# Causal mask of an attention stage as operand rows instead of separate mask matmuls

## The diff under test

The mask is made of 43 further rows of both operands (rows 78 to 120). Row r of the key operand holds a power of two at the positions of group r (three neighbouring positions) and a large one at all later groups; row r of the query operand holds a negative power of two at the positions of group r and zero elsewhere. Their product is hugely negative where the key lies behind the query and negligible or zero elsewhere. So a diagonal block is one matmul of 121 rows. The wide matmul that used to cover it is cut into a plain part of the columns before (or behind) the block, with 75 or 78 rows, and the diagonal block; where the unit is the block alone, there is no plain part. The mask rows are constant: they are loaded once into each of the three buffers, 43 rows of 8 KB a side, for the first buffer when the stage starts, for the second after its first parts are stored, for the third after the first row maxima. The diagonal block of a max unit now reads the three rows of the negated maximum too, so these are loaded with zeros in each step, one DMA more (`LOADS` goes from 5 to 6 transfers). The identity and the two triangles on GpSimd and the waits for them are gone.

```diff
+MASK_GROUP = 3
+MASK_ROWS = -(-P // MASK_GROUP)
+ROWS_DIAGONAL = ROWS_ALL + MASK_ROWS
...
-LOADS = 5 * 16
+LOADS = 6 * 16
...
-    sp.dma_start(G.ka[s.buf][ALIBI_AT:ALIBI_AT + 6].rearrange("r h n -> r (h n)"), I["c_alibi"][s.n]).then_inc(G.here[s.buf], 16)
+    sp.dma_start(G.ka[s.buf][ALIBI_AT:ALIBI_AT + 6].rearrange("r h n -> r (h n)"), I["c_alibi"][s.n, 0:6, :]).then_inc(G.here[s.buf], 16)
+    sp.dma_start(G.qa[s.buf][MAX_AT:MAX_AT + 3].rearrange("r h n -> r (h n)"), I["c_alibi"][s.n, 6:9, :]).then_inc(G.here[s.buf], 16)
...
+                def load_mask_rows(b):
+                    for side, operand in enumerate((qa[b], ka[b])):
+                        sp.dma_start(operand[ROWS_ALL:ROWS_DIAGONAL].rearrange("r h n -> r (h n)"),
+                                     I["c_mask"][side]).then_inc(mask_rows_here[b], 16)
+
...
                 for n in range(2):
                     emit_load_alibi(sp, G, I, Step(n, n, 0))
+                load_mask_rows(0)
                 for j in range(3):
                     sp.wait_ge(Q.part_done[0], j + 1)
                     emit_load_direct(sp, G, Q, 0, j)
                 keep_parts(0)
+                load_mask_rows(1)
                 sp.wait_ge(Q.parts_kept, 96)
                 emit_load(sp, G, I, Step(1, 1, 0))
                 emit_max_rows(sp, Step(0, 0, 0))
+                load_mask_rows(2)
...
-                pool.memset(ident_b[:], 0.0).then_inc(preset, 1)
-                pool.memset(mask_q[:], 0.0).then_inc(preset, 1)
-                pool.memset(mask_k[:], 0.0).then_inc(preset, 1)
                 pool.memset(maxima[:], -3.0e38).then_inc(preset, 1)
-                pool.wait_ge(preset, 4)
-                pool.affine_select(out=ident_b[:], in_=ident_b[:], compare_op=ALU.not_equal, fill=1.0,
-                                   base=0, pattern=[[-1, P]], channel_multiplier=1).then_inc(masks, 1)
...
-                pe.wait_ge(masks, 3)
+                pe.wait_ge(mask_rows_here[0], 2 * 16)
...
+                            if 0 < t.n < BUFS:
+                                pe.wait_ge(mask_rows_here[b], 2 * 16)
+                        diagonal = seg * HALF + width == (qt + 1) * P
+                        plain = width - P if diagonal else width
                         for h in range(heads):
-                            mm = pe.matmul(bank[:, h * width:(h + 1) * width], qa[b][0:ROWS_MAX, h0 + h, qt * P:(qt + 1) * P],
-                                           ka[b][0:ROWS_MAX, h0 + h, seg * HALF:seg * HALF + width],
-                                           start=(h == 0), stop=True, skip_group_check=True)
-                        if seg * HALF + width == (qt + 1) * P:
-                            for h in range(heads):
-                                mm = pe.matmul(bank[:, (h + 1) * width - P:(h + 1) * width], ident_b[:], mask_q[:],
-                                               start=False, stop=True, skip_group_check=True)
+                            if plain:
+                                mm = pe.matmul(bank[:, h * width:h * width + plain], qa[b][0:ROWS_MAX, h0 + h, qt * P:(qt + 1) * P],
+                                               ka[b][0:ROWS_MAX, h0 + h, seg * HALF:seg * HALF + plain],
+                                               start=(h == 0), stop=True, skip_group_check=True)
+                            if diagonal:
+                                mm = pe.matmul(bank[:, h * width + plain:(h + 1) * width],
+                                               qa[b][0:ROWS_DIAGONAL, h0 + h, qt * P:(qt + 1) * P],
+                                               ka[b][0:ROWS_DIAGONAL, h0 + h, qt * P:(qt + 1) * P],
+                                               start=(h == 0 and plain == 0), stop=True, skip_group_check=True)
...
-                        mm = pe.matmul(out, ka[s.buf][0:ROWS_ALL, h, j * P:(j + 1) * P],
-                                       qa[s.buf][0:ROWS_ALL, h, q0:(c + 1) * HALF], start=True, stop=True,
-                                       skip_group_check=True)
-                        if q0 == j * P:
-                            mm = pe.matmul(out[:, 0:P], ident_b[:], mask_k[:], start=False, stop=True,
+                        plain = q0 + P if q0 == j * P else q0
+                        if plain < (c + 1) * HALF:
+                            mm = pe.matmul(out[:, plain - q0:], ka[s.buf][0:ROWS_ALL, h, j * P:(j + 1) * P],
+                                           qa[s.buf][0:ROWS_ALL, h, plain:(c + 1) * HALF], start=True, stop=True,
+                                           skip_group_check=True)
+                        if plain > q0:
+                            mm = pe.matmul(out[:, 0:P], ka[s.buf][0:ROWS_DIAGONAL, h, j * P:(j + 1) * P],
+                                           qa[s.buf][0:ROWS_DIAGONAL, h, q0:plain], start=(plain == (c + 1) * HALF), stop=True,
                                            skip_group_check=True)
```

More of the change, by code:

```diff
@@ L50 @@
 ROWS_MAX, ROWS_ALL = PROD + 3, PROD + 6
-MASKED = -1.0e30
+MASK_GROUP = 3
+MASK_ROWS = -(-P // MASK_GROUP)
+ROWS_DIAGONAL = ROWS_ALL + MASK_ROWS
 SCORE_SCALE = float(1 / np.sqrt(np.float32(HD)))
@@ L1738, in stage_attention @@
         here = G.here = [M.sem(f"operands_here{b}") for b in range(BUFS)]
-        ones_here = M.sem("ones_here")
+        ones_here, mask_rows_here = M.sem("ones_here"), [M.sem(f"mask_rows_here{b}") for b in range(BUFS)]
         probs = [M.sb(f"probs{b}", [P, GH, HALF]) for b in range(PRING)]
@@ L1745, in stage_attention @@
         recips = [M.sb(f"recip{c}", [P, 4, GH, 2]) for c in range(2)]
-        ident_b, mask_q, mask_k = M.sb("ident_b", [P, P], bf16), M.sb("mask_q", [P, P], bf16), M.sb("mask_k", [P, P], bf16)
         max_here = [M.sem(f"max_rows_here{b}") for b in range(BUFS)]
-        preset, masks, blanked = M.sem("preset"), M.sem("masks"), M.sem("v_blanked")
+        preset, blanked = M.sem("preset"), M.sem("v_blanked")
         scores, exps, pv = M.sem("scores"), M.sem("exps"), M.sem("pv")
@@ L2086, in _ @@
                     emit_side_vector(dve, S, Q, ("v", 0, c))
-                dve.wait_ge(masks, 3)
-                dve.wait_ge(preset, 4)
+                dve.wait_ge(preset, 1)
                 dve.wait_ge(S.start_set, 2)
@@ L2703, in alibi_rows, with mask_rows @@
     rows = np.stack(parts, 1).reshape(HEADS // GH, GH, 3, SEQ).transpose(0, 2, 1, 3).reshape(HEADS // GH, 3, GH * SEQ)
-    rows = np.concatenate([rows, np.ones_like(rows)], 1)
+    rows = np.concatenate([rows, np.ones_like(rows), np.zeros_like(rows)], 1)
     return np.tile(rows, (BATCH, 1, 1))
+def mask_rows():
+    group, place = np.arange(P) // MASK_GROUP, np.arange(P) % MASK_GROUP
+    row = np.arange(MASK_ROWS)[:, None]
+    step = lambda n: np.exp2(46.0 * n - 69.0)
+    of_key = np.where(group == row, step(place), np.where(group > row, step(MASK_GROUP), 0.0))
+    of_query = np.where(group == row, -np.exp2(-28.0) / step(place), 0.0)
+    return np.tile(np.stack([of_query, of_key]), (1, 1, GH * TB)).astype(mybir.dt.np(bf16))
 def layouts(a):
@@ L2722, in layouts @@
         "bq": f["L1_attn_bq"][gdh, None], "bk": f["L1_attn_bk"][gdh, None], "bv": f["L1_attn_bv"][None],
-        "c_alibi": alibi_rows(),
+        "c_alibi": alibi_rows(), "c_mask": mask_rows(),
         "Wo": f["L1_attn_Wo"], "bo": f["L1_attn_bo"][None],
```

## The program it belongs to

```python
q, k, v = ...   # B = 4, T = 1024, 16 heads of 8
attn = jnp.einsum('bhqd,bhkd->bhqk', q, k) / jnp.sqrt(jnp.asarray(hd, x.dtype))
attn = attn + -slopes[None, :, None, None] * (Tt - 1 - jnp.arange(Tt))[None, None, None, :]
causal = jnp.tril(jnp.ones((Tt, Tt), dtype=bool))[None, None, :, :]
attn = jnp.where(causal, attn, jnp.finfo(x.dtype).min)
p = jax.nn.softmax(attn, axis=-1)
out = jnp.einsum('bhqk,bhkd->bqhd', p, v).reshape(Bb, Tt, C)
return out @ Wo + bo
```

## The kernel as it stood

| | |
|---|---|
| time, three runs | 1458.05, 1465.62, 1470.31 us |
| the profiled execution | 1467.62 us, span 1465.9 us |
| granted TensorE clock, mean | 0.851 |
| busy, share of the span | PE 75%, PEld 44%, DVE 58%, ACT 36%, POOL 32% |
| PE, instructions | 7039 |
| DVE, row maxima (L2119) | 624 reductions, 391.2 us busy, mean 644 ns |
| ACT, exponentials (L2056) | 384, 300.7 us busy, mean 809 ns |
| DMA | 112.19 MB, mean 77 GB/s |

### One profiled run, no edit

How to read it: one execution, slowest core, us unless ns; L and a number is a source line. 1 busy time by engine, 2 the same in 40 slices (tenths; PEclk the granted TensorE clock), 3 DMA queues, 4 the chain that set the end, 5 groups by cost and what they waited for, 6 DMA issues and landing times. The chain is left out here.

```text
span 1465.9 us, 20848 instructions
## 1 busy us (share of the span) xinstructions
PE 1093.4 (75%) x7039; PEld 649.1 (44%) x7039; DVE 846.1 (58%) x2172; ACT 528.9 (36%) x832; POOL 474.0 (32%) x468
## 2 busy tenths in 40 slices
PE   4762148914898999999999999977679716595684
PEld 3661135712243444444454344424558605573343
DVE  4766820043867786878777877741775303463354
ACT  1330013403165556565666546455213101121132
POOL 3110054145226002610153114244351371406362
PEclk9975567965598899999999989798989957899798
DMA  3213013322303111311132234313445523422022
GB/s 101 82 56 117 1 34 105 95 43 84 87 14 94 36 36 48 95 35 50 46 98 59 67 85 125 123 45 100 131 138 161 146 65 85 115 76 55 21 53 55
DMA packets 111908, 112.19 MB, mean 77 GB/s; under 512 B 17445, under 2 KB 95013, under 8 KB 108773
## 3 DMA queue, kind: packets, MB, share of 16 engines
q1 hardware_dynamic: 74054, 72.00, 17.3%
q0 software_dynamic: 12048, 25.71, 6.3%
q10 hardware_dynamic: 25704, 13.18, 3.3%
HBM read 65.22 MB, written 41.94 MB: 73 GB/s over the span
## 5 line engine op out<-in xcount | busy, mean ns | idle before, releaser
L2119 DVE TENSOR_REDUCE maxima<-psum 128x1 f32<-128x512 f32 (+4 forms) x624 | 391.2, 644 | 125.5 <-PE psum L1938 61.9
L2056 ACT ACTIVATE probs<-psum 128x1024 f32<-128x1024 f32 (+3 forms) x384 | 300.7, 809 | 293.7 <-PE psum L1953 215.9
L1933 PE MATMUL psum<-ka,qa 75*128 75x512 bf16 (+3 forms) x528 | 171.7, 358 | 22.2 <-DVE maxima L2119 12.8
L114 POOL DMA_INDIRECT f_got<-expert_out,dense x128 | 127.8, 999 | 170.5 <-issue 70.8
L1966 PE MATMUL psum<-probs,v_wide 128*32 128x512 f32 (+3 forms) x1536 | 172.4, 522 | 0.0
L2362 PE MATMUL psum<-w_gu,g_xT 128*128 x384 | 106.6, 425 | 71.1 <-DVE g_h L2507 31.4
L2451 ACT ACTIVATE g_silu<-psum 128x512 f32<-128x512 f32 x80 | 47.8, 597 | 305.6 <-PE psum L2362 116.4
L1949 PE MATMUL psum<-qa,ka 78*128 78x512 bf16 (+3 forms) x528 | 148.1, 344 | 5.2 <-ACT probs L2056 4.2
L1426 POOL DMA_INDIRECT sorted<-x_rows,to_row x76 | 74.7, 983 | 220.0 <-ACT probs L2056 117.7
L1362 POOL DMA_INDIRECT w_gu<-expert_out,to_row x64 | 64.6, 1009 | 162.8 <-ACT probs L2056 103.2
L2362 PEld LDWEIGHTS psum<-w_gu,g_xT 128*128 128x128 f32 x384 | 75.8, 208 | 90.5 <-issue 80.6
(11 more groups left out here) (326 smaller groups left out, 1733.8 us busy)
## 6 DMA issues: line engine op xcount, KB each, us to landing
g_rows<-sorted SPq DMA_DIRECT2D x192, 64.0 KB
expert_out<-g_y ACTq DMA_DIRECT2D x48, 256.0 KB
qa<-q_steps SPq DMA_DIRECT2D x30, 192.0 KB
ka<-k_steps SPq DMA_DIRECT2D x10, 576.0 KB
w<-in_W SPq DMA_DIRECT2D x16, 256.0 KB
w_gu<-in_gu SPq DMA_DIRECT2D x4, 1024.0 KB
sorted<-blank SPq DMA_DIRECT2D x64, 64.0 KB
q_steps<-w_gu SPq DMA_DIRECT2D x12, 256.0 KB
```

The lines of the kernel that those rows point to most:

```text
L114: self.pool.indirect_dma_start(oob_is_err=False, **transfer).then_inc(self.landed[u], 16)
L1933: mm = pe.matmul(bank[:, h * width:(h + 1) * width], qa[b][0:ROWS_MAX, h0 + h, qt * P:(qt + 1) * P], ka[b][0:ROWS_MAX, h0 + h, seg * HALF: ...
L2056: act.activation(probs[k % PRING][:, 2 * pair:2 * pair + 2, 0:w], PS[:, 2 * pair:2 * pair + 2, 0:w], ACT.Exp).then_inc(exps, 1)
L2119: dve.tensor_reduce(maxima[:, seg, h0:h0 + heads, qt], bank[:, 0:heads * width].rearrange("p (h k) -> p h k", h=heads), AX.X, ALU.max).the ...
```

## Expected

TensorE was taken to bound the attention stage until VectorE takes over: 57 us removed, 13 us lost to waits, 44 us kept, the first mask load and GpSimd's set-up about cancelling. 1465.6 - 44 = 1421 us, range 1403 to 1447 us.

## Timing with the edit

The kernel needs nearly the same time, 0.35% more.

No gain, and a loss of about a third of a per cent: 1466.68 us (median of 42 runs, 1458.25 to 1484.46) against 1462.93 us for the kernel before (42 runs, 1448.53 to 1471.4). The ratio is 1.0035, 95% interval 1.0021 to 1.0049; it is taken over the fast runs alone, the medians over all. The profiled execution took 1464.25 us, 2.4 us less than the median of its kernel, and its span is 1462.5 us. The profiled execution before took 1467.62 us, 4.7 us more than its median.

A forecast was written before the change was run, and what follows sets the result against it.

The forecast's parts named there:

- The removed work is 1,024 x 0.056 = 57 us: TensorE's queue in the attention stage: removing 1,024 mask matmuls of 128 columns takes away 57 us net.
- the split costs nothing: Diagonal blocks on TensorE: each becomes its own matmul, the wide one is 128 columns shorter, and the extra weight load hides.
- The second and third loads of mask rows: Mask-row transfers for the second and third buffers, 0.7 MB each: fall where transfers are nearly idle before first use.
- 13 us go to waits for VectorE and 44 us arrive: Attention stage: TensorE waits more often for VectorE's reductions over two PSUM banks, 13 us; about 44 us of saving stay.
- near 90% after the change: VectorE in the attention stage: about 480 us of work against TensorE's 515 to 525 us, so near 90% busy.
- this rival: Attention's TensorE, waiting more, gets clock 0.86 instead of 0.97 over 520 us: costs 67 us, time near 1485; slower-by-over-1% chance 0.03.
- The first buffer's mask rows: Start of the attention stage: loading them overlaps the gathers and may cost 1 to 3 us.
- GpSimd's lost set-up: GpSimd loses six short set-up instructions, worth about the same as the first mask-row load's 1 to 3 us.
- What follows attention shifts earlier as a whole: The part of the kernel after the attention stage: moves earlier as a whole, with no separate gain or loss given.

## Review

### Why the prediction was wrong

Main cause of the outcome: about 53 us of TensorE work went from the 15 attention steps between the first and the last copy of a result to `outT`, but the steps became only 17.4 us shorter. The rest turned into idle time of TensorE, which waits for VectorE's row-max reductions, and into time at a lower clock. On top, one badly shaped transfer gave back 18.0 us as a wait at the stage's start. The net is a loss of 0.35% (ratio 1.0035). That VectorE's load decides how much of the saving arrives is shown by halving its reductions: then the same change took 43.1 us from the kernel instead of 11.8 us (both without the badly shaped transfer).

1. *The removed work is 1,024 x 0.056 = 57 us, and the split costs nothing.* Right. From start to start a diagonal block takes 0.06 us and the shortened wide product 0.16 us. Leaving the mask matmuls out altogether, with no split and no mask rows, gave the same length for the 15 steps (547.6 us) as the split with 48 mask rows (549.1 us). The Trainium skill, "TensorE: Matmul & The Clock Gate", section "Wait — 56ns, not 53.3ns?", gives 56 ns from start to start for 128 columns at the full clock; the 0.06 us of the trace agree.

2. *The second and third loads of mask rows fall where the DMA engines are nearly idle, so they are free.* Wrong: TensorE waited 18.0 us for step 1's operands. The engines had room (0.27 of them were busy from 362 to 370 us), but the sum put nothing for the load, as if it would spread over them. A transfer of 43 rows ran on one DMA engine: 27 GB/s and 0.07 of sixteen engines while TensorE waited, so 26 us for a buffer's mask rows, with the operands queued behind them. Loading 48 rows, 12% more bytes, removed the wait and brought the kernel from 1466.68 to 1451.24 us (ratio 0.9916, 0.9888 to 0.9945). The Trainium skill, "DMA: Bandwidth & Descriptors", section "Why a DMA increments its semaphore by 16 and not by 1", says that a transfer is spread over the largest number of engines up to 16 that divides the slowest dimension of both its sides: 43 is prime and gives one, 48 gives sixteen. The trace agrees for 43; for 48 it shows that several engines work (share 0.57 in place of 0.27 from 362 to 370 us), not how many.

3. *Of the 57 us, 13 us go to waits for VectorE and 44 us arrive.* This is the step that failed by most. The waits as such were sized well: in the 15 steps those that the profile puts down to VectorE rose from 26.6 to 40.1 us, by 13.5 us. But of 53 us removed there only 17.4 us arrived, so 36 us were lost: TensorE's idle time rose by 17.8 us (35.0 to 52.8 us), the lower clock took about 7 us, and the other 11 us are not assigned; the ends of matmuls that nothing follows at once count as busy and may hold them. The loss does not come from the mask rows: with the mask matmuls simply left out and nothing in their place the kernel took 1462.04 us, against 1463.05 us for the kernel before beside it. I looked at VectorE's average load to see whether it would hold TensorE up, and read that wrong too: I took the 0.79 of 700 to 800 us for the whole stage and expected near 90% after the change. Over the 15 steps it was 75% before and 76% after, and at that load it held TensorE up all the same. In the program TensorE can be at most two max units ahead of the reductions. Halving the reductions (each maximum over every second column) alone took the kernel from 1463.05 to 1424.95 us, and with them halved the change was worth 43.1 us instead of 11.8 us. That it is the number of PSUM banks, two, was not tried.

4. *A lower clock is only the way to a slower end, and stands in the sum with nothing.* It belonged in the sum. In the 15 steps the time at 1.2 GHz was 61 us before and 75 us in the changed kernel. With 48 mask rows in place of 43 it was 99 us, and with the mask matmuls left out 113 us; half of what was added, 19 and 26 us, is lost, more than the further idle time took there (16 and 13 us). With the reductions halved it was 51 us, and 20 us with the change beside that. So the clock does not fall merely because the matmuls are fewer. Nor does it follow the idle time in any simple way: 52.8 us idle went with 75 us at the low level, 48.2 us with 113 us, 20.8 us with 51 us and 28.0 us with 20 us. What sets it is open. The clock of 0.86 that I had for this rival was not reached (0.93 in the changed kernel's steps), nor was its 1485 us.

5. *The first buffer's mask rows cost 1 to 3 us beside the gathers, GpSimd's lost set-up gives as much.* The first half held: from GpSimd's first gather to the norm's power it is 27.8 us where it was 25.7. With 48 rows it was 26.0 us, so this cost too comes almost wholly from the one-engine transfer. The second did not: after its set-up GpSimd had waited 3.4 us for VectorE anyway.

6. *What follows attention shifts earlier as a whole.* Nearly: it became 2.5 us longer (465.7 to 468.1 us), at a clock of 0.84 in place of 0.85.

Together, from the profiles: +11.5 - 17.4 + 2.5 = -3.4 us. The medians of 42 runs differ by +3.8 us. The 7 us between the two are those by which the profiled executions lie off their medians (4.7 us over before, 2.4 us under after), so each of the three parts is known only to within several us. The 17.4 us are rather too large: without the mask matmuls the steps lost 11.4 us, and with 48 rows 10.0 us.

### What to carry to other kernels

Before a new transfer is called free because the DMA engines have room, look at the number of rows in its outer dimension, and try it padded to a multiple of 16, as from 43 to 48 rows here; then look at which transfer is queued behind it. An engine that is 97% busy beside a partner at 80% need not be the only limit: halve the partner's work in a trial kernel first. Here that alone gave 38 us of 1463 us; taking 57 us of work from the busy engine alone gave 1 us (mask matmuls left out) or 12 us (the change with 48 rows); the change and the halved reductions together gave 81 us. A saving on the busy engine can turn into waits and a lower clock until the partner's work shrinks too. And compare a profile's execution with the median of its kernel before the parts of two profiles are subtracted.

### What the runs showed of the hardware

A transfer issued on SyncE's queue with 43 rows of 8 KB moved at 27 GB/s on one DMA engine, and the issues behind such transfers stood in the sequencer: three operand loads took 13.3 us to issue, where they took 2.1 us behind transfers of 48 rows. With 48 rows the two transfers of a buffer landed in 8.8 us.

TensorE's granted clock did not come back at once when it was busy without a gap. In the kernel without mask matmuls it was busy for 10.00 of the 10 us from 400 to 410 at 0.50, and had 0.65 over the next ten. In the kernel before it was busy for 15.00 of the 15 us from 470 to 485 at 0.50, after 1.97 us of work in the 5 us ahead. In the changed kernel the row of 384 to 404 us shows 1.28 us of work at 0.50, and TensorE then worked for 7.2 of the 9 us from 404 to 413 us at 0.50 as well.
